# Factor order, comparison engine and ten transposes in a four-stage residual kernel

### What does this kernel compute?

```python
K = 2.0 * jnp.einsum('hn,hnl->hl', Ct, jnp.exp(P)).real        # 32 channels, 64 states, 512 steps
y = jnp.fft.irfft(uf * kf[None], n=n)[..., :Lq] + u * D[:, None]
x = x + y * mask[:, None, :]
...
y = jnp.einsum('bet,bt->be', x, mask) / denom                  # masked mean, 5 taps, sigmoid
x = x + x * gate[:, :, None]
...
lora_delta = lora_B @ lora_A * (LORA_ALPHA / LORA_RANK)
normalized = (weight + lora_delta).reshape(O, I // GROUP, GROUP) / scale
quantized = cb[jnp.searchsorted(thresholds, normalized, side='left')]
x = x + x @ (quantized * scale + lora_delta).T
...
x = x + jnp.einsum('bct,bcd->bdt', x, weights[condition])
```

### Which lines change?

VectorE forms both factors for channels 0 to 7 first and for channels 8 to 31 afterwards, and ScalarE's sines follow that order. On TensorE the low-rank products come after the first part of the impulse responses, and ten transposes of the identity into a bank that nothing reads follow them. The other two parts of the responses come after the first pair of the convolution, and the slot table after the second. The comparisons of the quantisation go from ScalarE (a quarter of the weight at a time) to VectorE (the whole weight in one instruction per slot), the lowest code's fill goes from GpSimd to ScalarE, and the weight's load is issued behind the third Hankel tile.

```diff
--- before.py
+++ after.py
...
                 sp.dma_start(xrows[:, g, :], x_rows[g]).then_inc(in_x[g], 16)
-            sp.dma_start(w_in[:, :, :], weight.rearrange("(t p) i -> p t i", p=P)).then_inc(S["in_w"], 16)
+            sp.dma_start(lb[:, :, :], lora_B.rearrange("(t p) r -> p t r", p=P)).then_inc(S["in_lb"], 16)
+            sp.dma_start(la[:, :], lora_A).then_inc(S["in_la"], 16)
             for k, lengths in enumerate((len_conv, len_gate)):
                 sp.dma_start(leni[:, k, :], bass.AP(lengths.tensor, 0, [[0, P], [1, B]])).then_inc(S["in_len"], 16)
             sp.dma_start(cwt[:, :], bass.AP(conv_w.tensor, 0, [[0, P], [1, TAPS]])).then_inc(S["in_cw"], 16)
-            sp.wait_ge(S["consts"], 1)
-            sp.dma_start(kpad[:, L:PAD], zpad[:, :]).then_inc(S["pad_written"], 16)
-
             sp.wait_ge(S["pad_written"], 16)
             for i in range(NPAIR):
                 for k, (h0, _) in enumerate(K_PARTS):
@@ -247,6 +245,8 @@
                     sp.dma_start(hank[:, 0, 1, :], hankel_rows(0)[:, 1, :]).then_inc(in_hank[0], 16)
                 else:
                     sp.dma_start(hank[:, i % NSLOT, :, :], hankel_rows(i)).then_inc(in_hank[i % NSLOT], 16)
+                if i == NSLOT - 1:
+                    sp.dma_start(w_in[:, :, :], weight.rearrange("(t p) i -> p t i", p=P)).then_inc(S["in_w"], 16)
                 if i == 6:
                     sp.wait_ge(S["sel_eye"], 1)
                     sp.dma_start(wsel_dram[:, :], wsel[:, :]).then_inc(S["sel_written"], 16)
@@ -295,17 +295,7 @@
             g.tensor_scalar(d_one[:, :], dcol[:, :], 1.0, None, ALU.add).then_inc(S["d_one_ready"], 1)
 
 
...
-            pool.wait_ge(S["in_cond"], 16)
-            g.indirect_dma_start(wsel[:, :], None, cond_W.rearrange("k c d -> k (c d)"),
-                                 bass.IndirectOffsetOnAxis(ap=condi[:, 0:1].bitcast(U32), axis=0)).then_inc(S["sel_in"], 16)
-
-
+            pool.wait_ge(S["kfac"], 2)
...
                 g.tensor_scalar(keep[:, c, :], lenf[:, 0, :], pcol[:, 0:1], float(P * c), ALU.subtract, ALU.is_gt)
                 last = g.tensor_scalar(mask2[:, c, :], lenf[:, 1, :], pcol[:, 0:1], float(P * c), ALU.subtract, ALU.is_gt)
             last.then_inc(S["masks"], 1)
+
+
+            pool.wait_ge(S["in_cond"], 16)
+            g.indirect_dma_start(wsel[:, :], None, cond_W.rearrange("k c d -> k (c d)"),
...
             act.dma_start(dcol[:, :], D.rearrange("(o h) -> o h", o=1)).then_inc(S["in_d"], 16)
             act.dma_start(cin[0:H, :, :], C).then_inc(S["in_c"], 16)
-            act.dma_start(lb[:, :, :], lora_B.rearrange("(t p) r -> p t r", p=P)).then_inc(S["in_lb"], 16)
-            act.dma_start(la[:, :], lora_A).then_inc(S["in_la"], 16)
             act.wait_ge(S["consts"], 1)
+            act.dma_start(kpad[:, L:PAD], zpad[:, :]).then_inc(S["pad_written"], 16)
             a.activation(warm[:, :], quarter_rad[:, :], ACT.Tanh).then_inc(S["warm"], 1)
 
             a.activation(pm[:, 13, :], pm[:, 6, :], ACT.Square).then_inc(S["trig_done"], 1)
+            def sines_of_blocks(k):
+
+                h0, h1 = FACTOR_PARTS[k]
+                act.wait_ge(S["sinU_in"], k + 1)
+                a.activation(fU[:, 0, h0:h1, :], fU[:, 1, h0:h1, :], ACT.Abs).then_inc(S["abs_done"], 1)
+                a.activation(sU[:, 1, h0:h1, :], fU[:, 1, h0:h1, :], ACT.Sin, scale=-TWO_PI).then_inc(S["sin_done"], 1)
+                act.wait_ge(S["abs_done"], k + 1)
+                a.activation(sU[:, 0, h0:h1, :], fU[:, 0, h0:h1, :], ACT.Sin, bias=quarter_rad[:, 0:1], scale=-TWO_PI).then_inc(S["sin_done"], 1)
+
+            def sines_within(k):
+
+                h0, h1 = FACTOR_PARTS[k]
+                act.wait_ge(S["sinV_in"], k + 1)
+                a.activation(sV[:, h0:h1, :], fV[:, h0:h1, :], ACT.Sin, bias=phase_rad[:, 0:1], scale=-TWO_PI).then_inc(S["sin_done"], 1)
+
             x_evac(1)
...
             x_evac(4)
-            act.wait_ge(S["sinU_in"], 1)
-            a.activation(fU[:, 0, :, :], fU[:, 1, :, :], ACT.Abs).then_inc(S["abs_done"], 1)
             square(3)
-            act.wait_ge(S["abs_done"], 1)
-            a.activation(sU[:, 0, :, :], fU[:, 0, :, :], ACT.Sin, bias=quarter_rad[:, 0:1], scale=-TWO_PI).then_inc(S["sin_done"], 1)
             square(4)
-            a.activation(sU[:, 1, :, :], fU[:, 1, :, :], ACT.Sin, scale=-TWO_PI).then_inc(S["sin_done"], 1)
+            x_evac(5)
             square(5)
-            x_evac(5)
+            square(6)
+            sines_of_blocks(0)
+            square(7)
+            x_evac(6)
+            sines_within(0)
+            for g in range(7, NG):
+                x_evac(g)
             act.wait_ge(S["lbT_done"], 1)
             a.mul(lbT[:, :], psX[0][0:R, :], 0.5).then_inc(S["lbT_sb"], 1)
-            square(6)
-            x_evac(6)
-            square(7)
-            x_evac(7)
-            act.wait_ge(S["sinV_in"], 1)
-            for h0, h1 in FACTOR_PARTS:
-                a.activation(sV[:, h0:h1, :], fV[:, h0:h1, :], ACT.Sin, bias=phase_rad[:, 0:1], scale=-TWO_PI).then_inc(S["sin_done"], 1)
-            x_evac(8)
+            kernels_out(0)
             delta_evac(0)
-            x_evac(9)
+            sines_of_blocks(1)
             delta_evac(1)
-            x_evac(10)
-            x_evac(11)
             delta_evac(2)
-            x_evac(12)
+            sines_within(1)
             delta_evac(3)
-            x_evac(13)
-            x_evac(14)
-            x_evac(15)
-            for k in range(len(K_PARTS)):
-                kernels_out(k)
+
+
+            def lowest_code(t0, t1):
+
+                act.wait_ge(S["scodes_ready"], 1)
+                a.copy(quant[:, t0:t1, :].rearrange("p t (g k) -> p (t g) k", k=P),
+                       scodes[:, 0, 4 * t0:4 * t1].unsqueeze(2).to_broadcast([P, 4 * (t1 - t0), P])).then_inc(S["init"], 1)
 
             def upper(i):
                 act.wait_ge(S["sel_loaded"], 16 * GB)
                 a.activation(g_hi[:, :, :].rearrange("p g (b d) -> p g b d", b=GB)[:, :, b, :], wrows[:, :, :], ACT.Copy,
                              scale=own[:, b:b + 1]).then_inc(S["g_hi_ready"], 1)
-
-            def beyond(j, t):
-
-                act.wait_ge(S["below_ready"], 1)
-                act.wait_ge(S["nrm_sb"], t + 1)
-                if j:
-                    act.wait_ge(S["overlaid"], 4 * (j - 1) + t + 1)
-                a.activation(msk[:, t, :].bitcast(F32), nrm[:, t, :], ACT.Relu, bias=below[:, j:j + 1]).then_inc(S["beyond"], 1)
 
             def mt_upper(c):
                 act.wait_ge(S["wT_done"], c + 1)
@@ -474,10 +470,12 @@
                     a.copy(toep[:, 0, 1, :], hank[:, 0, 1, ::-1]).then_inc(S["turned"], 1)
                 else:
                     a.copy(toep[:, i % NSLOT, :, :], hank[:, i % NSLOT, :, ::-1]).then_inc(S["turned"], 1)
-
-                if i < 2 * FAST_SLOTS:
-                    beyond(i // 2, 2 * (i % 2))
-                    beyond(i // 2, 2 * (i % 2) + 1)
+                if 1 <= i < len(K_PARTS):
+                    kernels_out(i)
+                if i == 0:
+                    lowest_code(0, 2)
+                if i == 2:
+                    lowest_code(2, 4)
                 if i >= UPPER_LAG:
                     upper(i - UPPER_LAG)
                 if i >= LOWER_WEFF:
...
+            def block_product(k):
+
+                h0, h1 = FACTOR_PARTS[k]
+                par_step(v.tensor_tensor, tU[:, h0:h1, :], tw[:, h0:h1].unsqueeze(2).to_broadcast([P, h1 - h0, AS]),
+                         ramp[:, 0:AS].unsqueeze(1).to_broadcast([P, h1 - h0, AS]), ALU.mult)
+
...
+            def within_product(k):
+
+                h0, h1 = FACTOR_PARTS[k]
+                within_step(v.tensor_tensor, tV[:, h0:h1, :], tau[:, h0:h1].unsqueeze(2).to_broadcast([P, h1 - h0, RS]),
+                            ramp[:, 0:RS].unsqueeze(1).to_broadcast([P, h1 - h0, RS]), ALU.mult)
+
...
+            def double(step, mag, k, of, part):
+                w, (h0, h1) = 1 << k, FACTOR_PARTS[part]
+                dve.wait_ge(S["pow_chain"], of + 1)
+                step(v.tensor_tensor, mag[:, h0:h1, w:2 * w], mag[:, h0:h1, 0:w],
+                     pows[of][:, h0:h1].unsqueeze(2).to_broadcast([P, h1 - h0, w]), ALU.mult)
+
+            def factors(k):
+
+                h0, h1 = FACTOR_PARTS[k]
+                hs = slice(h0, h1)
+                al = par[:, 0, hs].unsqueeze(2).to_broadcast([P, h1 - h0, AS])
+                be = par[:, 1, hs].unsqueeze(2).to_broadcast([P, h1 - h0, AS])
+                dve.wait_ge(S["par_chain"], n["par_chain"])
+                dve.wait_ge(S["sin_done"], 3 * k + 2)
+                v.tensor_tensor(sU[:, 0, hs, :], sU[:, 0, hs, :], al, ALU.mult)
+                par_step(v.tensor_tensor, sU[:, 1, hs, :], sU[:, 1, hs, :], be, ALU.mult)
+                dve.wait_ge(S["sin_done"], 3 * k + 3)
+                dve.wait_ge(S["magV_chain"], n["magV_chain"])
```

(194 more changed lines are left out.)

18 lines of the change are left out of this document (2 added, 16 removed).

### What does the profiler show before the change?

The page is one execution under the profiler, slowest core; times in us unless marked ns, Lnnn a source line. Parts: engine busy times, 40 slices in busy tenths (PEclk is TensorE's granted clock), DMA queues, the critical chain, the costliest instruction groups (busy, mean ns, idle before and its releaser), DMA issues.

```text
span 145.1 us, 2111 instructions
## 1 busy us (share of the span) xinstructions
PE 128.1 (88%) x705; PEld 107.7 (74%) x705; DVE 104.3 (72%) x247; ACT 70.9 (49%) x124; POOL 34.1 (23%) x49
## 2 busy tenths in 40 slices
PE   0369879996299999999999899999999999999991
PEld 0346725485199999999999788888888888888891
DVE  5899993699866888785555899959655555573351
ACT  0467797363499997597896430052211111111131
POOL 7150089200800000999454420000000000000000
PEclk9999995569857999999999999999999999999999
DMA  1899952001998968795400000000121211133313
GB/s 16 263 333 388 388 176 72 0 5 36 294 288 262 298 198 215 237 315 194 151 0 0 2 0 5 0 0 0 57 88 72 77 72 72 72 145 145 145 72 145
DMA packets 14379, 19.22 MB, mean 132 GB/s; under 512 B 5410, under 2 KB 5474, under 8 KB 14370
## 3 DMA queue, kind: packets, MB, share of 16 engines
q1 hardware_dynamic: 12416, 18.49, 37.9%
q10 hardware_dynamic: 1874, 0.35, 1.4%
q0 software_dynamic: 80, 0.26, 0.5%
HBM read 14.56 MB, written 4.54 MB: 132 GB/s over the span
## 4 chain that ended last, share of the span: by engine, by line
PE 80%; DVE 7%; DMA 6%; ACT 3%; issue 1%; SPq 1%
PE psC L1027 28%; PE psC L1039 10%; PE psC L1042 10%; PE psC L1047 10%; PE psC L944 4%; PE psX L937 4%; DMA hank<-kpad 2%; DMA cb<-in_condB_codebook_dram 2%; DVE tp L520 2%; DVE pm L520 2%; PE psX L1063 1%; PE psX L1061 1%; PE psX L1060 1%; DMA kpad<-ksb 1%; DVE ex L520 1%
## 5 line engine op out<-in xcount | busy, mean ns | idle before, releaser
L1027 PE MATMUL psC<-xT,toep 128*128 128x256 f32 (+1 forms) x248 | 41.0, 329 | 3.6 <-ACT toep L472 3.6
L1027 PEld LDWEIGHTS psC<-xT,toep 128*128 128x128 f32 x248 | 38.8, 203 | 5.7 <-issue 3.8
L501 ACT ACTIVATE y_hi<-psC,gate 128x512 fp32r<-128x512 f32 (+1 forms) x16 | 10.3, 662 | 31.8 <-PE psC L1047 12.1
L906 DVE SCALAR_TENSOR_TENSOR y_lo<-psC,gate,y_hi 128x512 fp32r<-128x512 f32 (+1 forms) x16 | 11.5, 716 | 18.2 <-ACT y_hi L501 18.2
L1039 PE MATMUL psC<-mt_hi,x_hi 128*128 128x512 f32 (+1 forms) x64 | 21.8, 382 | 0.7 <-ACT x_hi L441 0.7
L1042 PE MATMUL psC<-mt_lo,x_hi 128*128 128x512 f32 (+1 forms) x64 | 21.9, 381 | 0.0
L944 PE MATMUL psC<-ident,xrows 128*128 128x128 f32 x64 | 15.2, 416 | 7.2 <-DMA xrows<-in_x_dram 7.2
L944 PEld LDWEIGHTS psC<-ident,xrows 128*128 128x128 f32 x64 | 12.3, 218 | 11.0 <-issue 9.1
L778 DVE COPY_PREDICATED xT<-keep,psC 128x512 f32<-128x512 int32 x15 | 10.9, 727 | 9.3 <-PE psC L1027 9.3
L476 ACT COPY toep<-hank 128x1024 f32<-128x1024 f32 x15 | 15.6, 1040 | 3.2 <-PE psC L1027 2.3
L1047 PE MATMUL psC<-mt_hi,x_lo 128*128 128x512 f32 (+1 forms) x64 | 16.1, 378 | 0.0
(11 more groups left out here) (218 smaller groups left out, 176.9 us busy)
## 6 DMA issues: line engine op xcount, KB each, us to landing
hank<-kpad SPq DMA_DIRECT2D x15, 512.0 KB, 4.8
xrows<-in_x_dram SPq DMA_DIRECT2D x16, 256.0 KB, 5.9
out_dram<-osb SPq DMA_DIRECT2D x8, 256.0 KB, 2.1
out_dram<-quant SPq DMA_DIRECT2D x8, 256.0 KB, 2.0
w_in<-in_L_cond_weight_dram SPq DMA_DIRECT2D x1, 1024.0 KB, 8.1
hank<-kpad SPq DMA_DIRECT2D x2, 256.0 KB, 3.7
wsel_dram<-wsel SPq DMA_DIRECT2D x1, 256.0 KB, 4.6
wrows<-wsel_dram SPq DMA_DIRECT2D x4, 64.0 KB, 3.6
```

The lines of the kernel that those rows point to most:

```text
L501: a.activation(y_hi[:, g % 4, part], y_bank(g, step)[:, part], ACT.Copy, scale=gate[:, g:g + 1]).then_inc(S["y_hi_sb"], 1)
L906: v.scalar_tensor_tensor(y_lo[:, g % 4, part], y_bank(g, step)[:, part], gate[:, g:g + 1], y_hi[:, g % 4, part].bitcast(F32), ALU.mult, AL ...
L1027: last = m.matmul(conv_bank(i, j)[:, o:o + n], toep[:, i % NSLOT, j, d * P:(d + 1) * P], xh[:, 0:n // GB, :], start=(d == 0), stop=(d == N ...
```

### What were the times without the change?

| What | Value |
|---|---|
| Time, median of 3 runs | 149.24 us (147.57 to 150.99) |
| Profiled execution: its own time, span | 147.62 us, 145.1 us |
| Busy: PE, DVE, ACT, POOL | 128.1, 104.3, 70.9, 34.1 us |
| Chain that ended last | PE 80%, DVE 7%, DMA 6%, ACT 3% |
| Of it: psC L1027 (convolution), psX L937 (low-rank products) | 28%, 4% |
| Merge L778, copy of a Hankel tile L476, mean of one | 727 ns, 1040 ns |
| Convolution of pair 12 (16 matmuls, L1027) | 2.35 us |
| Granted PE clock, 20 to 30 us, 30 to 40, 40 to 50, 50 to 60 | 0.58, 0.84, 0.72, 1.00 |

### Did it help?

The edit saved 5.8% of the run time.

The changed kernel takes 140.2 us (median of 4 runs, 139.57 to 141.14) against 149.48 us for the kernel before beside it (147.57 to 150.99): ratio 0.9424, 95% interval 0.9307 to 0.9542. The ratio and its interval leave out the run before of 150.99 us as a slow one, since it lies over 1.5% above the fastest. The profiled execution took 139.72 us with a span of 137.6 us, where before it took 147.62 us with 145.1 us. So two profiles differ by 7.5 us in span and 7.9 us in time; the rest of the 9.3 us between the medians is the spread of the runs before.

The account below looks back on a forecast made before the run. VectorE was to bound the kernel from the weight's landing to pair eleven, TensorE after that. Pair eleven at 63.1 us against 66.5 gave 3.4 us gained, perhaps 2 more; predicted 145.2 us, range 140.5 to 149.5.

Parts of the forecast that it names:

- the start would be earlier by 8.5 us: First convolution product on TensorE: low-rank products moved behind, first eight channels' factors formed alone; from 39.13 to near 30.5 us.
- part of it would not reach the end: Most of the 8.5 us is lost before pair eleven, which waits for VectorE's seventh merge; 3.4 us gained.
- stall some 4 us at the fifth pair: TensorE's fifth pair of channels waits for the first merge, after the first comparison at 42.4 us; some 4 us.
- VectorE would set the pace from the weight's landing to pair eleven: VectorE's slots take 5.55 us for two pairs, over TensorE's 4.7; TensorE bounds again from pair eleven.
- the weight's landing at 36 us: Weight's load, 8.1 us, goes out behind three Hankel tiles near 27.5 us and lands near 36.
- pair eleven at 63.1: On TensorE, pair eleven starts when VectorE's seventh merge ends at 63.1 us, against 66.5 before.
- some 2 us more for a weight that lands sooner: Beyond the 3.4 us gained at pair eleven, perhaps 2 us more if the weight lands sooner.
- the three slots: On VectorE, each a 1.4 us comparison, 2.7 us replacement and two 0.73 us merges, 5.55 us; three end at 59.
- Adding and scaling the weight: On VectorE after the weight lands: four pairs at about 1.3 us, 6.4 us with small steps, until 42.4.
- let the first products run at the high clock: Ten transposes fill part of TensorE's wait, so the first products should run at the high clock.
- The way to slower: Stall at the fifth pair drops TensorE's clock; pairs five to ten about 4.7 us each, kernel 155 us; slower by over 2% 0.09.
- moving the comparisons would gain nothing on the path: ScalarE's comparisons and their hand-offs are gone, but they lay under TensorE's time.

Follow-up runs that it names:

- a run that kept the high clock: Comparisons of the three slots put back on ScalarE, a quarter of the weight per instruction, against the changed kernel; 140.11 us, ratio 0.9542 to the kernel before.

### Why the time fell by more than forecast

The main cause of the gain is the earlier start of the convolution: its first product comes at 28.85 us instead of 39.13. Before, TensorE set the pace from there on; it reached the eleventh pair of channels at 66.34 us, 4.5 us after the merge for which that pair waits. After, it starts the pair at 58.68 us, as soon as the merge is done, and the gain ends there: 7.7 us, and 7.5 in the span. The second half of the start-up, from the factors to the first transfer, was made to deal with eight of 32 channels only. Both halves of that reordering are needed. With the factors of all channels prepared together again, and nothing else undone, the kernel took 147.11 us; with the low-rank products put back ahead of the first responses alone, 146.7 us at best and 152 us in most executions; with both as changed, 140.2 us; before, 149.48 us. Taken out singly, each costs 6.7 us or more, together more than the 9.3 us of the whole change, so they are not to be added. The rest of the reordering was not tried alone: the other channels' responses and the slot table behind the first two pairs, and the lowest code's fill on ScalarE.

Point by point:

- That the start would be earlier by 8.5 us was right in kind and 1.8 us short: 10.3 were measured.
- That part of it would not reach the end was right, but it is the smaller part: the forecast let 3.4 us of 8.5 reach pair eleven, and 7.7 of 10.3 did, with 2.6 given back. The account of where was incomplete. It expected TensorE to stall some 4 us at the fifth pair; there was hardly a stall there. The fifth pair started at 41.88 us, 2.50 us behind the fourth, where pairs without a wait follow each other every 2.4. The other channels' responses (1.9 us) and the slot table (0.4 us), which stand among the four pairs ahead, kept TensorE busy until then. The forecast had left those products out. The waits came later, 0.45 us at the sixth pair and 1.36 ahead of the eleventh.
- That VectorE would set the pace from the weight's landing to pair eleven was right: the chain of waits runs through it there, and leaving out the ten transposes, with which the first pair took 1.6 us less, left pair eleven where it was, once that profile's start, later by 0.69 us, is taken off.
- The step that failed is the size of that stretch. The forecast put the weight's landing at 36 us and pair eleven at 63.1; measured were 33.28 and 58.68. Of the 4.4 us, 2.7 are the landing: the weight's load took 8.68 us, near the 8.1 of the profile before, but it was issued at 24.58 us instead of 27.5. The start as a whole was 1.65 us earlier than forecast, and the issue lies 4.3 us ahead of the first product, not 3.0. The forecast had itself allowed some 2 us more for a weight that lands sooner. Another 1.9 are the three slots, each a comparison, a replacement and two merges: 14.7 us from the first comparison to the last merge's end, against 5.55 times three. A slot takes 4.88 us from start to start. The forecast had added the lengths that the timeline prints, 0.73 for a merge, where the next instruction starts after 0.61.
- Adding and scaling the weight took 6.6 us where 6.4 were reckoned. With the two large sizes mended the same sum gives pair eleven at 58.5 us and a time of 140.6, instead of 145.2; the measured 140.2 lies just below the range of 140.5 to 149.5. Three small readings of the forecast were loose. From the third slot's end to pair eleven it named terms of 3.2 us (2.50 and a merge) and counted 4.1, which is what was measured (4.2), with 0.56 us of waiting and a small step of 0.37 among it. Pair eleven started at 66.34 us before, not at 66.5. And 3.4 us off 149.24 are 145.8, so that 145.2 holds 0.6 us without a term.
- The ten transposes were expected to let the first products run at the high clock. In the profile they ran at the low one themselves, and the first pair began at it (2.39 and 3.30 us; 1.31 and 2.59 in a run that kept the high clock). Without them the first pair took 4.93 us, and the kernel 140.78 us, a difference of 0.6 us that the one trace has ahead of the transposes already (the load of the codebook took 3.90 us instead of 3.23). Whether they help the clock is not shown: it was low from 23.6 to 30.4 us with them, falling ahead of the first of them at 26.66, and from 26.5 to 33.3 without. They do not show in the time.
- The way to slower, a stall that drops the clock for pairs five to ten, did not come: the granted clock is 1.00 from 35 to 130 us.
- That moving the comparisons would gain nothing on the path was right: with them back on ScalarE, a quarter at a time, the kernel took 140.11 us. VectorE loses 3.6 us of comparisons and waits for ScalarE instead.

What the stretch behind the start now waits for is several things close together. With the weight loaded early, so that VectorE did not wait 3.06 us for it, the span fell by 0.8 us only, because the slot table from TensorE came next. Without the ten transposes, too, VectorE waited 0.56 us for the slot table.

### What carries over to other kernels?

Where a long stage can start on a part of its input, cut the whole chain ahead of it to that part, on every engine at once: cutting it on one engine alone left little of the gain here (147.11 us, or 146.7 at best, of 149.48 and 140.2). Forecast from start-to-start distances, not from printed lengths, as soon as an engine runs without gaps. And when a start moves by ten microseconds, move every issue that hangs on it as well, before asking which arrives last.

### What did the hardware show that was not expected?

- One and the same order of work ahead of the convolution ran at either clock. In the profile of the changed kernel the granted clock was 0.50 (1.2 of 2.4 GHz) from 23.6 to 30.4 us, though TensorE had no gap over 1.04 us in the 12 us ahead of its fall; with only the comparisons moved back, far behind that point, it stayed at 1.00. The Trainium skill (TensorE: Matmul & The Clock Gate, What's actually happening) says that "the default state is throttled, and activity releases the throttle"; the trace agrees, as the clock came back at about 30.4 us, with TensorE busy since 24.69.
- The kernel with the low-rank products in front had two lengths, 146.7 to 147.1 and 151.7 to 154.2 us. The two longer ones that were profiled have the low clock from about 19 to 32 us and from 20 to 34 us. Over the whole execution the shorter ones had a mean granted clock of 0.976 and the longer ones of 0.929 to 0.943; where the shorter ones keep the high clock was not seen.
- Four replacements of a quarter of the weight each took 2.60 us on VectorE, and one of the whole 2.58: there was nothing to gain from fewer instructions.
